# Decoder layer on eight cores: the third weighted part of the column one-hots moves from VectorE to GpSimd

### What does this kernel compute?

```python
s1, i1 = jax.lax.top_k(sim[0], K)
s2, i2 = jax.lax.top_k(sim[1], K)
all_idx = (i1[..., :, None] * NUM_KEYS + i2[..., None, :]).reshape(B, T, HEADS, K * K)
all_scores = (s1[..., :, None] + s2[..., None, :]).reshape(B, T, HEADS, K * K)
final_scores, pk = jax.lax.top_k(all_scores, K)
final_idx = jnp.take_along_axis(all_idx, pk, axis=-1)
wd = expert_down[final_idx]
wu = expert_up[final_idx]
hidden = jnp.einsum('btd,bthkd->bthk', x_norm, wd)
hidden = jax.nn.gelu(hidden, approximate=False)
hidden = hidden * jax.nn.relu(final_scores)
out = jnp.einsum('bthk,bthkd->btd', hidden, wu)
```

### Which lines change?

The third part of `colw` is no longer made by VectorE. GpSimd makes it in a new function `last_part`, in two operations a tile, each released by the `colhot` of its half; TensorE waits for it at the start of each half, by a semaphore of its own. `by_pair` moves to where both engines' programs can call it.

```diff
--- before.py
+++ after.py
@@ -1484,6 +1484,7 @@
         sim_used = sem("f_sim_used")
         hot_parts = sem("f_hot_parts")
         colw_ready = sem("f_colw_ready")
+        last_part_ready = sem("f_last_part_ready")
         rows_ready = sem("f_rows_ready")
         h_ready = sem("f_h_ready")
         gel_done = sem("f_gel_done")
@@ -1505,13 +1506,18 @@
         NH, NW = NC // 4, P // 16
         EARLY = 10
         BEFORE_PICKS = 8
-        WPARTS = 3
+        WPARTS, DVE_PARTS = 3, 2
         TH, AW = 4, 2
 
         def picks_after(t):
 
             return NH - 1 if t > 0 else NH // 2 - 1
 
+
+        def by_pair(v, width):
+
+            pairs = v.rearrange("p (g t) -> p g t", t=PAIR)
+            return pairs.unsqueeze(2).to_broadcast([P, pairs.shape[1], width, PAIR])
 
         block = ctx.enter_context(nc.Block())
 
@@ -1562,6 +1568,7 @@
                 for g in range(NW):
                     if g % (NW // 2) == 0:
                         pe.wait_ge(colw_ready, 2 * t + g // (NW // 2) + 1)
+                        pe.wait_ge(last_part_ready, 2 * t + g // (NW // 2) + 1)
                     if g % (NW // TH) == 0 and g < NW - AW:
                         pe.wait_ge(rows_ready, t * (TH - 1) + g // (NW // TH) + 1)
                     if g >= NW - AW:
@@ -1711,11 +1718,6 @@
                     eqr = eq[side].rearrange("p j (k h) -> p j k h", h=FH)
                     TT(eqr, eqr, topf[:, side, :, :].unsqueeze(2).to_broadcast([P, K, K, FH]), ALU.mult).then_inc(pick_ready, 1)
 
-            def by_pair(v, width):
-
-                pairs = v.rearrange("p (g t) -> p g t", t=PAIR)
-                return pairs.unsqueeze(2).to_broadcast([P, pairs.shape[1], width, PAIR])
-
             def row_numbers(t):
                 dve.wait_ge(pickT_copied, 3 * t + 3)
                 STT(out=row[:, :], in0=hi[:, :], scalar=float(NK), in1=pickT[:, 0, :], op0=ALU.mult, op1=ALU.add).then_inc(row_ready, 1)
@@ -1738,7 +1740,7 @@
                     TT(colhot[:, pairs, :, :], steps2[:, 0:NC, :].unsqueeze(1).to_broadcast(shape),
                        by_pair(col[:, toks], NC), ALU.is_equal).then_inc(hot_parts, 1)
                     dve.wait_ge(hot_parts, 2 * t + half + 1)
-                    for n in range(WPARTS):
+                    for n in range(DVE_PARTS):
                         last = TT(colw[:, n, pairs], colhot[:, pairs, :, :], by_pair(wpart[:, n, toks], NC), ALU.mult)
                     last.then_inc(colw_ready, 1)
                     if t == QTILES - 1 and half == 0:
@@ -1814,10 +1816,22 @@
                     toks = slice(g * P // NW, (g + 1) * P // NW)
                     nc.gpsimd.tensor_tensor(wd[:, :, toks], gel[:, :, toks], wd[:, :, toks], ALU.mult).then_inc(gw_ready, 1)
 
+            def last_part(t):
+
+                for half in range(2):
+                    toks = slice(half * P // 2, (half + 1) * P // 2)
+                    pairs = slice(half * P // PAIR // 2, (half + 1) * P // PAIR // 2)
+                    pool.wait_ge(hot_parts, 2 * t + half + 1)
+                    if half == 0:
+                        pool.wait_ge(pickT_copied, 3 * t + 2)
+                    nc.gpsimd.tensor_tensor(colw[:, DVE_PARTS, pairs], colhot[:, pairs, :, :], by_pair(wpart[:, DVE_PARTS, toks], NC),
+                                            ALU.mult).then_inc(last_part_ready, 1)
+
             for t in range(QTILES):
                 if t > 0:
                     product(t - 1)
                 score_parts(t)
+                last_part(t)
```

### What does the profiler show before the change?

How to read it: one execution, slowest core, us unless ns; L and a number is a source line. 1 busy time by engine, 2 the same in 40 slices (tenths; PEclk the granted TensorE clock), 3 DMA queues, 4 the chain that set the end, 5 groups by cost and what they waited for, 6 DMA issues and landing times. The chain is left out here.

```text
span 590.4 us, 11862 instructions; the slowest of 8 cores (586.6 to 590.4 us)
## 1 busy us (share of the span) xinstructions
PE 524.1 (89%) x4318; PEld 443.5 (75%) x4318; DVE 486.4 (82%) x1603; ACT 361.1 (61%) x679; POOL 146.9 (25%) x168
## 2 busy tenths in 40 slices
PE   1999999999999999999788999498599899599778
PEld 1467888878888788878567887277497799499676
DVE  4668888898889888897757756899999999998960
ACT  2348788878888788878534442236954962962710
POOL 3042333333333333323042000010440250071000
PEclk9999999999999999999979778589599899989979
DMA  6332112111111121157059200000000000000000
GB/s 157 116 83 59 39 42 42 42 38 36 39 33 40 33 41 41 28 142 238 2 184 320 107 1 2 0 2 2 2 2 1 12 3 2 1 13 2 1 11 9
DMA packets 19766, 29.05 MB, mean 49 GB/s; under 512 B 6396, under 2 KB 14332, under 8 KB 19324
## 3 DMA queue, kind: packets, MB, share of 16 engines
q1 hardware_dynamic: 19708, 28.30, 18.1%
HBM read 18.72 MB, written 1.05 MB: 33 GB/s over the span
## 5 line engine op out<-in xcount | busy, mean ns | idle before, releaser
L298 PE MATMUL b_ps_s<-g_trig_r,b_uv 128*128 128x512 f32 x384 | 112.1, 400 | 0.6 <-DVE g_room L610 0.6
L537 DVE CUSTOM_DVE_ANT_0 b_sx<-b_ps_s,b_odd 128x512 f32<-128x512 f32 x128 | 83.2, 687 | 27.9 <-ACT b_odd L430 26.3
L447 ACT CAST b_pT<-b_ps_t 128x512 fp32r<-128x512 f32 x128 | 68.9, 591 | 31.0 <-PE b_ps_t L309 30.7
L574 DVE TENSOR_TENSOR b_pT<-b_ps_t,b_pT 128x512 fp32r<-128x512 f32 x128 | 81.8, 680 | 1.7 <-ACT b_pT L447 1.7
L438 ACT ACTIVATE b_probs<-b_sx,b_nmax 128x1024 f32<-128x1024 f32 x64 | 73.9, 1155 | 11.3 <-DVE b_nmax L541 10.7
L298 PEld LDWEIGHTS b_ps_s<-g_trig_r,b_uv 128*128 128x128 f32 x384 | 67.6, 189 | 12.0 <-DVE g_room L610 1.0
L324 PE MATMUL b_ps_o<-b_pT,g_vr 128*128 128x512 f32 x256 | 69.9, 396 | 1.1 <-DVE b_pT L574 0.7
L309 PE MATMUL b_ps_t<-g_ident,b_probs 128*128 128x128 f32 x512 | 66.6, 273 | 3.2 <-ACT b_probs L438 3.1
L309 PEld LDWEIGHTS b_ps_t<-g_ident,b_probs 128*128 128x128 f32 x512 | 59.3, 141 | 13.4 <-ACT b_probs L438 5.8
L1575 PE MATMUL f_ps_w<-f_colw,f_rowhot 128*128 128x32 bf16 x1536 | 42.5, 182 | 23.9 <-ACT g_bench L1662 14.3
L1575 PEld LDWEIGHTS f_ps_w<-f_colw,f_rowhot 128*128 128x128 bf16 x1536 | 41.3, 100 | 26.4 <-issue 17.9
(11 more groups left out here) (224 smaller groups left out, 887.7 us busy)
## 6 DMA issues: line engine op xcount, KB each, us to landing
g_ks<-g_room SPq DMA_DIRECT2D x64, 64.0 KB, 2.3
g_dn<-in_f_dnT_dram SPq DMA_DIRECT2D x1, 4096.0 KB, 18.4
g_up<-in_f_up_dram SPq DMA_DIRECT2D x1, 4096.0 KB, 29.8
g_qv<-g_km SPq DMA_DIRECT2D x64, 32.0 KB
g_bench<-in_f_wqT_dram SPq DMA_DIRECT2D x1, 2048.0 KB, 10.5
a_x<-in_x_dram SPq DMA_DIRECT2D x4, 256.0 KB, 5.2
g_qu<-g_xrT SPq DMA_DIRECT2D x32, 32.0 KB, 2.0
g_qu<-g_x SPq DMA_DIRECT2D x32, 32.0 KB, 2.0
```

Of the source, the lines that this page charges most:

```text
L298: nc.tensor.matmul(ps_s[:, s % 2, w, :], uv[:, u, pu, w, q], trig_r[:, pt, w, :], start=(n == 0), stop=False)
L447: nc.scalar.copy(pT[:, h % 2, 0, 4 * g:4 * g + 4, i * P:(i + 1) * P], ps_t[:, g, :].rearrange("p (j n) -> p j n", j=4)).then_inc(hi_done, 1)
L537: nc.vector.tensor_tensor_reduce(out=sx[:, s % 2, n * PAIRS:(n + 1) * PAIRS], in0=ps_s[:, s % 2, 0, :], in1=odd[:, s % 2, :], scale=1.0, s ...
L574: nc.vector.tensor_tensor(pT[:, h % 2, 1, at[0], at[1]], ps_t[:, g, :].rearrange("p (j n) -> p j n", j=4), pT[:, h % 2, 0, at[0], at[1]].b ...
```

### How fast was the old version?

| | us |
|---|---|
| median of 3 runs (lowest, highest) | 611.55 (593.4, 633.98) |
| profiled execution, its own time | 592.22 |
| span of its slowest core (all cores 586.6 to 590.4) | 590.4 |
| TensorE busy in the span | 524.1 (89%) |
| VectorE busy | 486.4 (82%) |
| ScalarE busy | 361.1 (61%) |
| GpSimd busy | 146.9 (25%) |

### What was expected?

The prediction took VectorE to bound the kernel where the change acts: eight halves at 4.56 - 1.17 = 3.39 us more, 27.1 us, added to 593.4 us make about 620.5 us. It predicted 621 us, range 606 to 641.

### Faster or slower?

The edit cost 3.0% of the run time.

The changed kernel is slower: 610.9 us median of 4 runs (610.52 to 654.52), against 602.47 us median of 4 for the kernel before (592.75 to 633.98). The ratio is 1.0303, 95% interval 1.0265 to 1.0341, about 18 us. The forecast was 621 us, 606 to 641.

What follows compares the result with a forecast made beforehand.

Steps and rivals of the forecast that it cites:

- VectorE bounds the stage: From the first tile's keys to the last tile's product, the chain of waits runs through VectorE's operations end to start.
- The engines exclude each other, and GpSimd gets in between two products: In each half tile, GpSimd's product, released by the column one-hot, holds up VectorE's remaining products: 3.39 us more per half.
- GpSimd's product takes 4.56 us, all of it added to VectorE's time: Each half's 2,048-element product, estimated from 256 and 512 elements, replaces 1.17 us on VectorE's chain; eight halves add 27.1 us.
- Wider gaps of TensorE, dearer strides of GpSimd or slack: Unsized: TensorE gaps and GpSimd strides dearer than recorded would add; slack where TensorE is busy with the result would subtract.
- Base and end: The least disturbed run of the kernel before, 593.4 us, plus 27.1 us makes about 620.5 us.
- The other side: GpSimd's 4.56 us end inside VectorE's following row one-hots, 9.3 us come off; chances 0.05 over 2% faster, 0.13 within 2%.

### Why the forecast had the right sign and mechanism, and a size that was off

The main cause of the 18 us is that VectorE and GpSimd wait for one another, for whole operations, when both make a product of operands in SBUF. In each half tile GpSimd's product got in between VectorE's two, and the second of these took 4.64 us in place of 1.17. Two parts took 5.79 us where three had taken 3.50, which is 2.29 us more in each of eight halves, 18.3 us on the engine that sets the end; VectorE's busy time in the stage rose by 18.0 us (162.04 to 180.01). With GpSimd's product cut to 64 of its 2,048 elements, and all semaphores and waits kept, two parts took 2.46 us and the span of a core at a high clock was 586.0 us in the median instead of 607. With the full product on input tiles other than those of VectorE's parts, nothing changed (4.66 us, and 607.2 us for the span); with GpSimd only writing for 3.6 us, VectorE's parts kept 1.22 us.

- **VectorE bounds the stage.** Held for a longer VectorE. Its busy time grew by 18.0 us and the stage by about 18.5 on core 1, and TensorE's weight matmuls waited for VectorE's row one-hots (20.5 us in all), not for GpSimd. For the kernel before it was read too broadly: there the chain of waits leaves VectorE in the third tile (rows at the end of this section), and while the slowdown came through whole, most of a gain did not.
- **The engines exclude each other, and GpSimd gets in between two products.** Held, as read from the kernel before: a 0.28 us VectorE product had taken 2.00 us beside GpSimd's, and a GpSimd product that began during a row one-hot had taken about 1.1 us more. The Trainium skill (SBUF — State Buffer, section Who interferes with whom) says that a VectorE instruction with two SBUF inputs contends with a GpSimd instruction that reads SBUF, not with one that only writes it; the trace agrees, with 4.64 us beside the product and 1.22 us beside the fills.
- **GpSimd's product takes 4.56 us, all of it added to VectorE's time.** This is the step that failed. The price was carried over from f32 products of 256 and 512 elements, at 2.13 ns per element. Released only after VectorE's last row one-hot of the tile, the bf16 product took 3.62 us, 0.9 us less; whether its type or its shape makes the difference isn't told apart. In collision it held VectorE for 5.79 - 2 x 1.17 = 3.45 us. Each half was forecast to cost 4.56 - 1.17 = 3.39 us more, and cost 2.29; eight halves were to cost 27.1 us and cost 18.3. The record of 4.66 us in the changed kernel looks like the estimate come true, but some 1.1 us of it are GpSimd's wait for VectorE's first part. The Trainium skill (GPSIMD Engine Reference, section 3.1) gives 4,497 ns for an fp32 addition of 2,048 elements, close to the estimate; for the bf16 product here the measured 3.62 us decides.
- **Wider gaps of TensorE, dearer strides of GpSimd or slack might add or take off.** Other things did. GpSimd's products of hidden values and weights, which follow its third part, now caught VectorE's last row one-hots (3.1 us more), and VectorE's candidate sums, which these products had held up before, got back 2.6 us in their two larger groups and 1.1 in the smallest. Neither was in the sum, and that they nearly cancel is luck. Wider gaps of TensorE were to add time; the last result matmuls took 14.05 us on core 1 in both kernels, so the clock added none there. That GpSimd's product came out shorter than estimated leaves dearer strides without a sign, though strides were not tested by themselves.
- **Base and end.** The base was the shortest run of the kernel before then known, 593.4 us. With the 18.3 us it gives 611.7, against 610.9 measured. The forecast of 621 was 10 us too high, of which 27.1 - 18.3 = 8.8 us are the product: 7.5 its price, the rest that it held VectorE for 3.45 us and not for its whole 3.62. The range held.
- **The other side, 584 us, if the two engines had overlapped and VectorE had saved its 9.3 us.** That was too good as well. With the collision all but removed by the 64-element product, the cores at a high clock gained 2.4 us on the kernel before (588.4 to 586.0), not 9.3. The likely reason, read from the chain of waits of the kernel before and not tested by itself, is that ScalarE's row one-hots and then TensorE bind from the third tile on. On core 1 (start us, us, engine, tile, line):

```profile
500.32 4.83 ACT f_rowhot L1642 x16
...
507.08 4.73 ACT f_rowhot L1642 x16
...
514.81 6.31 PE f_ps_w L1575 x221
...
523.20 14.39 PE f_ps_h L1543 x128
```

### What carries over to other kernels?

Before moving part of a full VectorE's work to GpSimd, ask which operations of VectorE run meanwhile: if both are products of two operands in SBUF, as here, nearly the whole of GpSimd's product is added to VectorE's time, and the move pays only if it is shorter than what it relieves (here 3.45 us held against 1.17 us saved). Free slots for GpSimd are those in which VectorE searches (0.2 us an operation, beside GpSimd or not) or has an operand in PSUM (its output sum kept 0.41 us beside GpSimd's products), and the price of putting the work there is how late its consumer gets it (in the run that released GpSimd after the row one-hots, TensorE once waited 9.5 us for it). Price an operation from rows of its own type, and from a record without a wait in it.

### What did the runs show of the hardware?

- GpSimd's record of a product includes its wait for VectorE: 64 elements were recorded with 1.33 us (a GpSimd subtraction of 128 f32 elements took 0.43) and 2,048 with 4.66 us behind a running VectorE part, 2,048 with 3.62 us when VectorE was at its searches. Two such products back to back, released after VectorE's row one-hots, took 7.2 us together, twice the 3.62.
- GpSimd's product of 2,048 bf16 elements took 3.62 us, where f32 products of 256 and 512 elements had pointed to 4.56.
- Fills by GpSimd (1.80 us for 2,048 bf16 elements) left VectorE's two-input products untouched, 1,217 to 1,226 ns in all 16.
